# Local attention in a fused eight-stage kernel: values projected once, half-tiles paired in ScalarE's evictions, key blocks of half the queries in reverse order

## Chip, cores and metric

One core of one Trainium2 chip runs the whole program. The metric is device time in microseconds of one execution, median of the runs. The engines named below are TensorE (PE), VectorE (DVE), ScalarE (ACT), GpSimd (POOL) and SyncE (SP); each runs its own queue in order, and they meet at semaphores.

## What is computed

The reference is a chain of eight stages on x of 8 sequences of 512 tokens with 128 features; each adds its result to x. The change lies in the fourth, a local attention of depth 2. Cut to what matters:

```python
def shift_token(t):                       # half of the features come from the token before
    t1, t2 = jnp.split(t, 2, axis=-1)
    t2 = jnp.pad(t2, ((0, 0), (1, 0), (0, 0)))[:, :-1]
    return jnp.concatenate([t1, t2], axis=-1)

def local_attention(q, k, v):             # HEADS 8, DIM_HEAD 64, WINDOW 64
    ...
    bk, bv = (look_around(bk), look_around(bv))     # the window before, then the own window: 128 keys
    sim = jnp.einsum('bhwid,bhwjd->bhwij', bq, bk)
    mask = (i < j) | (i > j + WINDOW) | (j == -1)
    sim = jnp.where(mask, -jnp.finfo(sim.dtype).max, sim)
    attn = jax.nn.softmax(sim, axis=-1)
    out = jnp.einsum('bhwij,bhwjd->bhwid', attn, bv)

def _layer(x, ...):
    q, k, v = jnp.split(shift_token(x) @ wqkv, 3, axis=-1)
    q, k = rotary_xpos(l2norm(q) * qs, l2norm(k) * ksc)
    x = x + local_attention(q, k, v) @ wo
    ...                                   # then a gated feed-forward part
```

## The kernel before

`l1_ffn` runs two layers, and in each `local_attention` (line 1956) and then `geglu`. `local_attention` works on tiles of 128 tokens, four in a sequence (`TPS`), 32 in all (`N`). The tokens lie along the columns of `h` (features on partitions, the shift already made by POOL in `shifted`, with a pad of 64 columns ahead). The loop over `at` runs 37 times; in one step each engine does its part of several tiles at different ages:

- PE: `project` q and k of tile `at` (line 2058, from `h` and `w` into a bank of `ps_m`), `scores` of tile `at - 2`, `project` v and vo of tile `at`, `turn_p` (two groups of four transposes of the weights p) of tile `at - 3`, `turn` of q and k of tile `at - 1` (four transposes each), after each fourth tile `output` (eight passes), and `weigh` of tile `at - 3`, 32 matmuls of weights and values into `ps_o`.
- ACT: `square` of q and k, `take_o`, `take_v("v")`, `exps` of tile `at - 2` for even heads, `take_v("vo")`, `exps` for odd heads, `take_turned` of q and of k.
- DVE: `total` of q and k (sums of squares), `maxima` (line 2226, then the bias, 2229), `products` of q and of k with the rotary tables (2219), `take_p` twice (2240), `inverse`, and `add_y` (2246) after `output`.
- POOL: `scale` of p, `rnorm`, `rotate` of q and k, and `shifted` for a later sequence.

Each 64 queries see 128 keys. For the upper half of a tile (`u = 1`) these are the tokens of the tile itself. For the lower half they are the last 64 tokens before the tile and its first 64. So values are projected twice: `v` from the tile's own 128 columns, and `vo` from 128 columns that begin 64 earlier (line 2056). `v` and `vo` lie in one tile, `VRING` 4 deep, and `weigh` picks one by `1 - u`. In `scores` the keys of either half are 128 neighbouring columns of `kT` (line 2073). The band mask is put into PSUM first, by a matmul with the identity (line 2067).

The eight results per step that go through `ps_m` share five banks in turn. `order` (line 2023) lists the tasks in PE's order, `where` gives each its bank and its turn, and a task waits until the one five places ahead of it has been taken out (`fill_wait`, `take_wait`, semaphores `filled` and `emptied`). With eight tasks a step the second group of p waits for the bank of q, which DVE frees after `products("q")`, and qT for that of k.

Of the kernel before, what the change touches and what calls it, by code (L numbers as in the profile page):

```python
# [13 lines left out]
P = 128  # L14
NSEQ = 8
SEQ = 512
TPS = SEQ // P
# [22 lines left out]
def at_least(engine, sem, n):  # L40

    if n > 0:
        engine.wait_ge(sem, n)
# [1912 lines left out]
def local_attention(nc, yT, c, t, layer):  # L1956

    H, D, WINDOW = 8, 64, 64
    PAIRS = H // 2
    INNER = H * D  # L1960
    PAD = WINDOW
    N = NT
    BANKS, VRING, QRING = 5, 4, 3
    with ExitStack() as ctx:
# [14 lines left out]
        kT = ph.sb("kT", [P, 2, PAIRS, PAD + SEQ])  # L1979
        v = ph.sb("v", [P, VRING, 2, INNER])  # L1980
        nm, bias, s, r = (ph.sb(n, [P, 2, 2, PAIRS]) for n in ("nm", "bias", "s", "r"))
# [12 lines left out]
        with nc.Block() as block:  # L1994
# [15 lines left out]
            @block.vector  # L2010
            def _(dve):
                dve.memset(half[:], -0.5)
                dve.memset(kT[:], 0.0)
                dve.wait_ge(loaded, 16 * 6)
                for qt in range(TPS):
                    dve.tensor_tensor(tables[:, qt], tables[:, qt], scales[:].unsqueeze(2).to_broadcast([P, 2, 2, D]), ALU.mult)
# [7 lines left out]
        for at in range(N + 5):  # L2024
            order += [(kind, at - late) for kind, late in (("q", 0), ("k", 0), ("v", 0), ("vo", 0), ("pe0", 3), ("pe1", 3), ("qT", 1), ("kT", 1))
                      if 0 <= at - late < N]
            if at >= 4 and (at - 4) % TPS == TPS - 1:
                order.append(("y", (at - 4) // TPS))
# [20 lines left out]
        def _(pe):  # L2049
            def project(kind, n):  # L2050
                b, qt = divmod(n, TPS)
                task = (kind, n)
                if kind == "q" and qt == 0:
                    pe.wait_ge(h_ready, b + 1)
                ps = fill_wait(pe, task)
                first = qt * P + (0 if kind == "vo" else PAD)
                part = {"q": 0, "k": 1, "v": 2, "vo": 2}[kind]
                mm = pe.matmul(ps, h[:, b % 2, first:first + P], w[:, part * INNER:(part + 1) * INNER], start=True, stop=True)  # L2058
                mm.then_inc(full(task), 1)

            def scores(n):
# [7 lines left out]
                for i in range(PAIRS):  # L2069
                    for u in range(2):  # L2070
                        for e in range(2):
                            rows = slice(64 * e, 64 * e + 64)
                            first = qt * P + 64 * u
                            mm = pe.matmul(ps_s[64 * u:64 * u + 64, e, i, :], qT[rows, n % QRING, i, 64 * u:64 * u + 64],
                                           kT[rows, b % 2, i, first:first + P], start=False, stop=True, skip_group_check=True,
                                           tile_position=(64 * e, 64 * u))
# [20 lines left out]
            def weigh(n):  # L2097
                pe.wait_ge(pT_ready, 2 * (n + 1))
                pe.wait_ge(v_ready, 2 * (n + 1))
                at_least(pe, o_taken, n)  # L2100
                for i in range(PAIRS):
                    for u in range(2):
                        for e in range(2):
                            head = 2 * i + e
                            mm = pe.matmul(ps_o[64 * e:64 * e + 64, i, 64 * u:64 * u + 64], v[:, n % VRING, 1 - u, head * D:(head + 1) * D],
                                           pT[:, n % 2, e, i, 64 * u:64 * u + 64], start=True, stop=True, tile_position=(0, 64 * e))
                mm.then_inc(pv_done, 1)
# [9 lines left out]
            for at in range(N + 5):  # L2117
# [5 lines left out]
                if live(at):  # L2123
                    project("v", at)
                    project("vo", at)
                if live(at - 3):
# [11 lines left out]
        def _(act):  # L2138
# [5 lines left out]

            def take_v(kind, n):
                task = (kind, n)
                ps = take_wait(act, task)
                at_least(act, pv_done, n - VRING + 1)
                act.copy(v[:, n % VRING, 0 if kind == "v" else 1, :], ps).then_inc(v_ready, 1)
                act.drain().then_inc(free(task), 1)  # L2150
# [33 lines left out]
            for at in range(N + 5):  # L2184
# [3 lines left out]
                if live(at - 4):  # L2188
                    take_o(at - 4)
                if live(at):  # L2190
                    take_v("v", at)
                if live(at - 2):
                    exps(at - 2, 0)
                if live(at):
                    take_v("vo", at)
                if live(at - 2):
# [70 lines left out]
        def _(pool):  # L2267
            def shifted(b):
                y = cols(yT, b)
                if b >= 2:  # L2270
                    bank, nth = where["vo", TPS * (b - 1) - 1]
                    pool.wait_ge(filled[bank], nth + 1)
# [168 lines left out]
def constants():  # L2441
# [25 lines left out]
    inside = (jj >= i64) & (jj <= i64 + 64)  # L2467
    band = np.stack([np.where(m, 0, -1e30) for m in (inside, inside & ((np.arange(P) >= 64)[:, None] | (jj >= 64)))], 1)
    sel32 = np.zeros((3, 32, 16, P), np.float32)
    sel32[:, np.arange(32)[:, None], np.arange(32)[:, None] // 2, np.arange(32)[:, None] % 2 * 64 + np.arange(64)] = 1  # L2470
# [80 lines left out]
```

## Time and profile before

| | before |
|---|---|
| median of 3 runs | 3819.42 us (3817.58 to 3830.89) |
| the profiled execution, its own time | 3811.48 us |
| its span, first to last instruction | 3809.7 us |
| mean granted clock of TensorE | 0.862 |
| busy share of the span | PE 76%, DVE 55%, ACT 46%, POOL 31% |
| local attention, both layers | 1331 to 1712 us and 1848 to 2232 us of the span |

The page of the profile gives the shares over all stages; what one stage is worth is read from that stage alone. In the rows further down, times are microseconds from the start of the span; a duration of a matmul includes the modelled end of its pipeline, so two starts tell more than a start and an end. The clock is given as the granted share of TensorE's full speed.

### The profile page before, as it was taken

To read this page: it belongs to the slowest core of one execution; us is meant where nothing else is said; L and a number is where in the kernel's file an instruction comes from. 1 tells how busy PE (TensorE), PEld (TensorE's weight loads), DVE (VectorE), ACT (ScalarE), POOL (GpSimd) and SP (SyncE) were. 2 spreads that over 40 slices of the span, in tenths; PEclk is the share of its full clock that TensorE was granted. 3 is DMA by queue.
4 is the path that set the end of the run, shared out by engine and by line. 5 is a ranking of instruction groups with operands and counts; after the bars stand their busy time and mean duration, and the time that the engine had idled before them with its cause. 6 is when DMAs were issued, how large, how long until landed. Compare 5 with 4: busy or idle time off the path is not lost. (4 is left out here: it accounts for less than half of the span.)

```text
span 3809.7 us, 48847 instructions
## 1 busy us (share of the span) xinstructions
PE 2879.6 (76%) x15668; PEld 1375.4 (36%) x15668; DVE 2108.0 (55%) x3822; ACT 1768.5 (46%) x3765; POOL 1172.8 (31%) x1105
## 2 busy tenths in 40 slices
PE   5767677646888688876788867548999499986688
PEld 2447671121222244442344433333444022222333
DVE  3455636734677266652466633445555388872577
ACT  4422245541565566654476753431223157776222
POOL 0023232312343288860488810132000433300000
PEclk8878887775798899998899988868999579998799
DMA  1033000004221000000000000000000312200000
GB/s 37 0 58 59 0 3 0 0 9 75 50 55 27 20 1 2 2 2 6 19 2 2 1 7 0 5 26 1 0 0 0 59 45 47 49 17 0 21 0 22
DMA packets 87297, 69.51 MB, mean 18 GB/s; under 512 B 42936, under 2 KB 80592, under 8 KB 86832
## 3 DMA queue, kind: packets, MB, share of 16 engines
q1 hardware_dynamic: 87088, 66.93, 8.5%
q8 instruction: 106, 1.74, 0.2%
q14 instruction: 103, 0.84, 0.1%
HBM read 47.51 MB, written 19.40 MB: 18 GB/s over the span
## 5 line engine op out<-in xcount | busy, mean ns | idle before, releaser
L1192 DVE TENSOR_REDUCE l3a_mx<-l3a_psa 128x1 f32<-128x512 f32 x512 | 320.3, 684 | 106.8 <-PE l3a_psa L1041 103.3
L1131 ACT ACTIVATE l3a_pt<-l3a_pss 128x512 f32<-128x512 f32 x512 | 270.4, 600 | 88.5 <-PE l3a_pss L1051 84.4
L1189 DVE CUSTOM_DVE_ANT_0 l1a_psa<-l1a_psa,l1a_maskw 128x384 f32<-128x384 f32 (+3 forms) x512 | 238.8, 520 | 128.1 <-PE l1a_psa L1041 126.2
L2058 PE MATMUL l1l_psm<-l1l_w,l1l_h 128*128 128x512 f32 x512 | 261.9, 636 | 36.3 <-POOLq L2275 33.8
L1131 ACT ACTIVATE l1a_pt<-l1a_pss 128x256 f32<-128x256 f32 (+3 forms) x512 | 189.7, 447 | 150.7 <-PE l1a_pss L1051 147.7
L2160 ACT ACTIVATE l1l_p<-l1l_pss,l1l_bias,l1l_rn 128x128 f32<-128x128 f32 x512 | 227.4, 454 | 32.7 <-DVE l1l_bias L2229 14.1
L1626 ACT ACTIVATE l2fx_sg<-l2fx_psa 128x512 f32<-128x512 f32 (+1 forms) x136 | 81.2, 597 | 244.0 <-PE l2fx_psa L1571 243.9
L2282 POOL TENSOR_TENSOR l1l_rn<-l1l_ss,l1l_half 128x16 f32<-128x16 f32 x64 | 187.1, 2924 | 9.7 <-issue 9.1
L2294 POOL TENSOR_TENSOR l1l_turnable<-l1l_prod 128x256 f32<-128x256 f32 x256 | 180.2, 725 | 31.1 <-issue 30.6
L2209 DVE TENSOR_REDUCE l1l_ss<-l1l_sq 128x8 f32<-128x512 f32 x128 | 87.4, 685 | 156.2 <-ACT l1l_sq L2143 155.8
L1041 PE MATMUL l3a_psa<-l3a_kst,l3a_qst 48*128 48x512 bf16 x512 | 145.6, 423 | 30.9 <-DMA l3a_kst<-l3a_scratch 24.3
L2219 DVE TENSOR_TENSOR l1l_prod<-l1l_psm,l1l_tables 128x1024 f32<-128x1024 f32 x128 | 156.7, 1224 | 16.1 <-issue 13.0
L1041 PE MATMUL l1a_psa<-l1a_kst,l1a_qst 48*128 48x384 bf16 (+3 forms) x512 | 127.3, 359 | 35.7 <-DMA l1a_kst<-l1a_scratch 24.5
L1673 DVE TENSOR_TENSOR l2fx_lt<-l2fx_sg,l2fx_psb 128x512 f32<-128x512 f32 x128 | 88.0, 687 | 116.8 <-PE l2fx_psb L1571 113.8
L1226 POOL TENSOR_SCALAR_AFFINE_SELECT l1a_pt<-l1a_pt 128x512 f32<-128x512 f32 x128 | 81.1, 634 | 227.3 <-ACT l1a_pt L1131 224.7
L1051 PE MATMUL l3a_pss<-l3a_qst,l3a_kst 50*128 50x512 bf16 x512 | 125.8, 394 | 23.3 <-ACT l3a_pt L1131 23.2
L1066 PE MATMUL l3a_pso<-l3a_pt,l3a_v 128*32 128x512 f32 x1024 | 137.7, 611 | 0.0
L1051 PE MATMUL l1a_pss<-l1a_qst,l1a_kst 50*128 50x256 bf16 (+3 forms) x512 | 112.7, 337 | 32.6 <-ACT l1a_pt L1131 25.7
L1593 PE MATMUL l2fx_pso<-l2fx_gated,l2f_wo 128*128 128x512 f32 x256 | 132.1, 596 | 2.6 <-DVE l2fx_gated L1680 2.6
L2306 POOL TENSOR_TENSOR l1l_p<-l1l_p,l1l_r 128x1024 f32<-128x1024 f32 x64 | 121.3, 1895 | 40.1 <-DVE l1l_r L2234 29.5
L2058 PEld LDWEIGHTS l1l_psm<-l1l_w,l1l_h 128*128 128x128 f32 x512 | 89.4, 194 | 121.3 <-issue 75.7
L1016 POOL MEMSET l3a_kst<- 128x12288 bf16 x1 | 10.3, 10342 | 371.7 <-POOLq L50 371.7
(530 smaller groups left out, 6571.3 us busy)
## 6 DMA issues: line engine op xcount, KB each, us to landing
l1a_scratch<-l1a_parts SPq DMA_DIRECT2D x8, 768.0 KB, 3.5
l1a_qst<-l1a_scratch SPq DMA_DIRECT2D x96, 64.0 KB
l1a_kst<-l1a_scratch SPq DMA_DIRECT2D x96, 64.0 KB
l3a_scratch<-l3a_parts SPq DMA_DIRECT2D x8, 768.0 KB, 3.3
l3a_qst<-l3a_scratch SPq DMA_DIRECT2D x96, 64.0 KB
l3a_kst<-l3a_scratch SPq DMA_DIRECT2D x96, 64.0 KB
l0t_w<-in_L_attn_toeplitz SPq DMA_DIRECT2D x32, 80.0 KB, 2.1
l_a_scratch<-l0d_tt SPq DMA_DIRECT2D x1, 2048.0 KB, 6.3
```

The lines of the kernel that those rows point to most:

```text
L1041: pe.matmul(ps_a[:, (n * G + g) % RING, 0:width(qt)], qst[rows, s % NSTACK, i, qt * P:(qt + 1) * P], kst[rows, s % NSTACK, i, 0:width(qt)] ...
L1051: pe.matmul(ps_s[:, (n * G + g) % RING, q_from(kt):SEQ], kst[rows, s % NSTACK, i, kt * P:(kt + 1) * P], qst[rows, s % NSTACK, i, q_from(kt ...
L1066: mm = pe.matmul(ps_o[32 * g:32 * (g + 1), q_from(kt):SEQ], v[:, s % 2, kt, half * G + g, e, :, :].rearrange("p a d -> p (a d)"), pt[:, n ...
L1131: act.activation(pt[:, n % NPT, g, q_from(kt):SEQ], ps_s[:, (n * G + g) % RING, q_from(kt):SEQ], ACT.Exp, scale=SCALE).then_inc(exped, 1)
L1189: dve.tensor_tensor_reduce(ps_a[:, (n * G + g) % RING, 0:wd], ps_a[:, (n * G + g) % RING, 0:wd], maskw[:, SEQ - wd:], 1.0, -3e38, ALU.add, ...
L1192: dve.tensor_reduce(of, ps_a[:, (n * G + g) % RING, 0:wd], AX.X, ALU.max).then_inc(a_taken, 1)
L1593: pe.matmul(ps_o[:, r, :], O, gated[0:m, n % NBUF, :], start=(u == 0), stop=(u == NU - 1 and not more)).then_inc(out_done, 1)
L2058: mm = pe.matmul(ps, h[:, b % 2, first:first + P], w[:, part * INNER:(part + 1) * INNER], start=True, stop=True)
L2160: act.activation(p[:, n % 2, e, i, :], ps_s[:, e, i, :], ACT.Exp, bias=bias[:, n % 2, e, i:i + 1], scale=rn[:, n % 4, 2 * i + e:2 * i + e ...
L2219: dve.tensor_tensor(prod[:, which].rearrange("p a (h d) -> p a h d", d=D), ps.unsqueeze(1).to_broadcast([P, 2, H, D]), tables[:, qt, which ...
L2282: pool.tensor_tensor(rn[:, n % 4], ss[:, n % 4], half[:], ALU.pow).then_inc(rn_ready, 1)
L2294: tt = pool.tensor_tensor(out[:, :, u, :], straight[:, :, u, :], crossed[:, :, 1 - u, :], ALU.add)
```

## The change

Values are projected once per tile, as `v`. `vo`, the values as the lower half of the queries needs them, is put together by ScalarE from the same PSUM bank: the first 64 tokens of a tile go to partitions 0 to 63 of this tile's `vo`, the last 64 to partitions 64 to 127 of the next tile's. So in `vo` the own half comes first and the earlier half second; the keys of the lower queries are read in the same order (two blocks of 64, reversed), and the mask is rolled by 64 for these queries. On ScalarE the copies of a tile's values (one of 128 partitions and two of 64) now stand together between the two groups of exponentials. The ring of values gets one place more, the list of tasks loses `vo`, and POOL's wait and PE's wait for values follow.

```diff
     N = NT
-    BANKS, VRING, QRING = 5, 4, 3
+    BANKS, VRING, QRING = 5, 5, 3
     with ExitStack() as ctx:
...
         kT = ph.sb("kT", [P, 2, PAIRS, PAD + SEQ])
-        v = ph.sb("v", [P, VRING, 2, INNER])
+        v, vo = ph.sb("v", [P, VRING, INNER]), ph.sb("vo", [P, VRING, INNER])
         nm, bias, s, r = (ph.sb(n, [P, 2, 2, PAIRS]) for n in ("nm", "bias", "s", "r"))
...
                 dve.memset(kT[:], 0.0)
+                dve.memset(vo[:, 0], 0.0)
                 dve.wait_ge(loaded, 16 * 6)
...
         for at in range(N + 5):
-            order += [(kind, at - late) for kind, late in (("q", 0), ("k", 0), ("v", 0), ("vo", 0), ("pe0", 3), ("pe1", 3), ("qT", 1), ("kT", 1))
+            order += [(kind, at - late) for kind, late in (("q", 0), ("k", 0), ("v", 0), ("pe0", 3), ("pe1", 3), ("qT", 1), ("kT", 1))
                       if 0 <= at - late < N]
...
                 ps = fill_wait(pe, task)
-                first = qt * P + (0 if kind == "vo" else PAD)
-                part = {"q": 0, "k": 1, "v": 2, "vo": 2}[kind]
+                first = qt * P + PAD
+                part = {"q": 0, "k": 1, "v": 2}[kind]
                 mm = pe.matmul(ps, h[:, b % 2, first:first + P], w[:, part * INNER:(part + 1) * INNER], start=True, stop=True)
...
                             first = qt * P + 64 * u
-                            mm = pe.matmul(ps_s[64 * u:64 * u + 64, e, i, :], qT[rows, n % QRING, i, 64 * u:64 * u + 64],
-                                           kT[rows, b % 2, i, first:first + P], start=False, stop=True, skip_group_check=True,
+                            keys = kT[rows, b % 2, i, first:first + P].rearrange("p (s k) -> p s k", s=2)
+                            mm = pe.matmul(ps_s[64 * u:64 * u + 64, e, i, :].rearrange("p (s k) -> p s k", s=2), qT[rows, n % QRING, i, 64 * u:64 * u + 64],
+                                           keys if u else keys[:, ::-1, :], start=False, stop=True, skip_group_check=True,
                                            tile_position=(64 * e, 64 * u))
...
                 pe.wait_ge(pT_ready, 2 * (n + 1))
-                pe.wait_ge(v_ready, 2 * (n + 1))
+                pe.wait_ge(v_ready, n + 1)
                 at_least(pe, o_taken, n)
...
                             head = 2 * i + e
-                            mm = pe.matmul(ps_o[64 * e:64 * e + 64, i, 64 * u:64 * u + 64], v[:, n % VRING, 1 - u, head * D:(head + 1) * D],
+                            mm = pe.matmul(ps_o[64 * e:64 * e + 64, i, 64 * u:64 * u + 64], (v if u else vo)[:, n % VRING, head * D:(head + 1) * D],
                                            pT[:, n % 2, e, i, 64 * u:64 * u + 64], start=True, stop=True, tile_position=(0, 64 * e))
...
                     project("v", at)
-                    project("vo", at)
                 if live(at - 3):
...
 
-            def take_v(kind, n):
-                task = (kind, n)
+            def take_v(n):
+                task = ("v", n)
                 ps = take_wait(act, task)
-                at_least(act, pv_done, n - VRING + 1)
-                act.copy(v[:, n % VRING, 0 if kind == "v" else 1, :], ps).then_inc(v_ready, 1)
+                at_least(act, pv_done, n - VRING + 2)
+                act.copy(v[:, n % VRING, :], ps)
+                act.copy(vo[0:64, n % VRING, :], ps[0:64, :]).then_inc(v_ready, 1)
+                act.copy(vo[64:P, (n + 1) % VRING, :], ps[64:P, :])
                 act.drain().then_inc(free(task), 1)
...
                     take_o(at - 4)
-                if live(at):
-                    take_v("v", at)
                 if live(at - 2):
...
                 if live(at):
-                    take_v("vo", at)
+                    take_v(at)
                 if live(at - 2):
...
                 if b >= 2:
-                    bank, nth = where["vo", TPS * (b - 1) - 1]
+                    bank, nth = where["v", TPS * (b - 1) - 1]
                     pool.wait_ge(filled[bank], nth + 1)
...
     band = np.stack([np.where(m, 0, -1e30) for m in (inside, inside & ((np.arange(P) >= 64)[:, None] | (jj >= 64)))], 1)
+    band[:64] = np.roll(band[:64], 64, 2)
     sel32 = np.zeros((3, 32, 16, P), np.float32)
```

## Rows read from the trace of the kernel before

**Rows 1.** Busy us (instructions) by engine, then clock: first layer's steady part.

```profile
1381.50:1672.90 291.40, 243.88 (x2389) 143.79 (x2389) 179.40 (x240) 201.49 (x598) 239.04 (x220) 1.00 0.01 1
```

**Rows 2.** Instructions in order of time (start, us), one step: DVE, PE.

```profile
1508.89 1.23 DVE L2226 TENSOR_REDUCE l1l_nm<-l1l_pss 128x8 f32<-128x1024 f32 x1 [0.21 <-PE l1l_pss L2074]
...
1510.20 0.17 DVE L2229 TENSOR_TENSOR l1l_bias<-l1l_nm,l1l_rn 128x8 f32<-128x8 f32 x1
...
1510.55 0.60 PE L2085 MATMUL l1l_psm<-main_ident,l1l_p 128*128 128x128 f32 x4
...
1511.63 0.66 PE L2085 MATMUL l1l_psm<-main_ident,l1l_p 128*128 128x128 f32 x4 [0.48 <-DVEq L2221]
...
1513.15 1.06 PE L2094 MATMUL l1l_psm<-main_ident,l1l_turnable 128*128 128x128 f32 x8 [0.86 <-DVEq L2221]
...
1514.80 1.15 PE L2105 MATMUL l1l_pso<-l1l_pT,l1l_v 128*64 128x64 f32 x32 [0.59 <-DVE l1l_pT L2240]
...
1515.88 1.98 PE L2058 MATMUL l1l_psm<-l1l_w,l1l_h 128*128 128x512 f32 x4
...
1517.70 0.59 PE L2067 MATMUL l1l_pss<-l1l_band,l1l_identb 128*128 128x512 bf16 x2
...
1518.23 1.10 PE L2074 MATMUL l1l_pss<-l1l_kT,l1l_qT 64*64 64x128 f32 x32
...
1519.43 1.22 DVE L2226 TENSOR_REDUCE l1l_nm<-l1l_pss 128x8 f32<-128x1024 f32 x1 [0.21 <-PE l1l_pss L2074]
```

**Rows 3.** The same view, ScalarE in the same step.

```profile
1509.89 0.58 ACT L2149 COPY l1l_v<-l1l_psm 128x512 f32<-128x512 f32 x1 [1.45 <-PE l1l_psm L2058]
...
1510.66 0.46 ACT L2160 ACTIVATE l1l_p<-l1l_pss,l1l_bias,l1l_rn 128x128 f32<-128x128 f32 x1 [0.19 <-issue]
...
1512.68 0.58 ACT L2149 COPY l1l_v<-l1l_psm 128x512 f32<-128x512 f32 x1 [0.15 <-issue]
...
1513.38 0.46 ACT L2160 ACTIVATE l1l_p<-l1l_pss,l1l_bias,l1l_rn 128x128 f32<-128x128 f32 x1
...
1515.40 0.59 ACT L2170 COPY l1l_qT<-l1l_psm 128x512 f32<-128x512 f32 x1 [0.15 <-issue]
...
1516.15 0.59 ACT L2173 COPY l1l_kT<-l1l_psm 128x512 f32<-128x512 f32 x1 [0.16 <-issue]
...
1517.05 0.60 ACT L2143 ACTIVATE l1l_sq<-l1l_psm 128x512 f32<-128x512 f32 x1 [0.31 <-PE l1l_psm L2058]
```

**Rows 4.** The same view, an early step: the squares don't wait for PE.

```profile
1357.85 0.58 ACT L2173 COPY l1l_kT<-l1l_psm 128x512 f32<-128x512 f32 x1
...
1358.60 1.08 ACT L2143 ACTIVATE l1l_sq<-l1l_psm 128x512 f32<-128x512 f32 x2 [0.17 <-issue]
...
1360.67 1.22 DVE L2226 TENSOR_REDUCE l1l_nm<-l1l_pss 128x8 f32<-128x1024 f32 x1 [0.16 <-PE l1l_pss L2074]
```

**Rows 5.** Groups by line, ScalarE: a copy of 96 partitions (busy, mean ns).

```profile
L1886 ACT COPY l2g_maskT<-l2g_pst 96x512 f32<-96x512 f32 x8 | 4.5, 584 | 10.7 <-PE l2g_pst L1898 10.6
```

**Rows 6.** In order of time, PE in first steps of the first layer.

```profile
1345.19 2.92 PE L2058 MATMUL l1l_psm<-l1l_w,l1l_h 128*128 128x512 f32 x4
...
1374.16 0.66 PE L2085 MATMUL l1l_psm<-main_ident,l1l_p 128*128 128x128 f32 x4 [0.87 <-POOLq L2307]
...
1375.32 0.66 PE L2085 MATMUL l1l_psm<-main_ident,l1l_p 128*128 128x128 f32 x4 [0.50 <-DVEq L2221]
...
1376.84 1.94 PE L2094 MATMUL l1l_psm<-main_ident,l1l_turnable 128*128 128x128 f32 x8 [0.86 <-DVEq L2221]
...
1378.71 1.74 PE L2105 MATMUL l1l_pso<-l1l_pT,l1l_v 128*64 128x64 f32 x32
```

**Rows 7.** Busy time by stretch, first steps of the first layer.

```profile
1356.10:1359.50 3.40, 2.88 (x9) 0.47 (x7) 0.47 (x2) 3.03 (x9) 2.88 (x5) 0.51 0.00 0
...
1376.60:1380.00 3.40, 3.16 (x32) 2.86 (x34) 1.63 (x4) 3.03 (x11) 2.92 (x4) 0.50 0.02 5
```

**Rows 8.** Instructions in order of time, PE: the output projection after a fourth tile.

```profile
1410.16 3.60 PE L2114 MATMUL l1l_psm<-l1l_oT,l1l_wo 128*128 128x512 f32 x8
```

## Prediction

> **What bounds the kernel now.** The chain of waits from the last instruction holds only the store of the result, so the stage was read by itself. I took the busy times by stretch first: the local attention, twice, takes about a fifth of the span, and in its steady part no engine is full; PE and POOL are busy for 244 and 239 of 291 us, ScalarE for 201, and TensorE's granted clock is 1.00, its level of 2.4 GHz [rows 1]. So a chain of waits sets the pace, not an engine. Then I took one step (one tile of 128 tokens) in order of time. Let M be the start of the row maxima on VectorE. One step runs from M at 1508.89 to M at 1519.43, 10.54 us [rows 2]. The reader should follow the chain there: maxima, VectorE's products and its two copies of the turned weights until PE can weigh the values 5.91 us after M; the 32 matmuls of `weigh`, 1.08 us to the next start; the projections of q and k, 1.82; the band and the scores until the next maxima, 1.73. That is 5.91 + 1.08 + 1.82 + 1.73 = 10.54 us, all of the step. The projections of v and vo, which the change is about, stand on PE behind the scores and are not in this chain.
>
> ScalarE runs a second chain beside it [rows 3]: first copy of values at 1509.89, four exponentials from 1510.66, second copy at 1512.68, four exponentials from 1513.38, the copies of qT and kT, the next square at 1517.05. That square waits for PE, so this chain has little slack (0.90 us from kT to the square, where 0.75 do without a wait [rows 4]).
>
> **The change, part by part.** Its own time: the profiled execution took 3811.48 us (span 3809.7 and 1.8 around it), 7.9 below the median of 3819.42. The differences below are put on either. Two layers have 28 steps each with all parts running, of which 7 end with the output projection: 42 plain steps and 14 output steps.
>
> Projection of vo removed. Two passes on PE go in each step. The four passes of q and k take 1.82 us until the next matmul [rows 2], so this is some 0.9 us of PE, 0.9 x 64 = 58 us in all, and none of it is on the chain: it lay beside the maxima and the products. Value on the path: zero, with a gain of up to 0.9 in each of the first four steps of a layer (7 us in all) as the other end. I take zero, since the step's chain does not go through it.
>
> ScalarE's evictions. Two copies become three, two of them of 64 partitions. No row has a 64-partition copy of 512 elements out of PSUM; the nearest is 96 partitions, 584 ns [rows 5], against 0.58 us for the full 128 [rows 3], so a half costs a whole one (bounds: nothing extra, if a half took half, to 0.6 us more; I take the whole one). Back to back, without a drain, two instructions of this kind start 1.08 - 0.60 = 0.48 us apart [rows 4]. All three now stand between the two groups of exponentials, so the first group no longer waits for a copy and can start when the bias is written, 1.48 us after M [rows 2], where it now starts 1.77 after M [rows 3]. New ScalarE chain from M: 1.48 to the exponentials; 2.02 for them; 0.48 + 0.48 + 0.70 for the three copies and the drain; 2.02; 0.75 for qT [rows 3]; 0.75 for kT; then 2.07 from the square to the maxima where the second square doesn't wait for PE [rows 4]. Sum 10.75 us, 0.21 over today's 10.54. So ScalarE's chain becomes the longer one, by little: 42 x 0.21 = 9 us.
>
> Output steps. The output projection now waits for the bank that the three copies free: 1.48 + 2.02 + 0.48 + 0.48 + 0.59 = 5.05 us after M and a drain. Today it stands behind eight transposes that start 4.26 after M and take 1.06 [rows 2], so it starts at about the same time. Cost nothing; if the drain is long, 0.2 us x 14 = 3.
>
> Fewer bank turns. Seven uses of five banks in a step, not eight: the transposes of p no longer wait for a bank; qT waits for the bank of q, kT for that of k. The bank of q is free at M + 2.74, where the second transpose of p gets it now, that of k at M + 4.26 [rows 2]. `weigh` still waits for VectorE's second copy, so its start stays at M + 5.91. Value zero on the path.
>
> Reversed key blocks, mask rolled by half. Same matmuls, same columns. No row has a moving operand read in blocks of reverse order: bounds 0 to the doubling of the scores (1.10 us [rows 2]); I take zero, as each run of 64 keys stays contiguous. VRING 5, the memset of vo (under 0.7 us per layer, beside the loads) and the changed waits of POOL and PE for values cost nothing: the waits are for work of an earlier step.
>
> **What the removed work was good for.** This carries the forecast. PE's idle time between the transposes and `weigh` is now 0.48 + 0.86 + 0.59 = 1.93 us a step, and the clock stays at 1.00 [rows 1, 2]. In one early step the same sequence had 0.87 + 0.50 + 0.86 = 2.23 us of gaps, and the clock was at 0.50, that is 1.2 GHz, right behind them [rows 6, 7]; eight transposes then took 1.94 us against 1.06, `weigh` 1.74 against 1.15 [rows 2, 6]. After the change the first group of p comes two passes (0.9 us) earlier than its M + 1.66 of today, the second follows without a wait, some 0.4 us later, and ends near M + 1.8; then qT at 2.74 (0.66 long, as a group of four today), kT at 4.26 (0.66), `weigh` at 5.91. Gaps: 0.9 + 0.9 + 1.0 = 2.8 us, more than where the clock fell. So I expect it to fall in most steps, just ahead of `weigh`, where PE's chain has only 0.21 us to spare.
>
> Price of one fall: `weigh` alone slow adds 1.74 - 1.15 = 0.59 us; the four projections take 2.92 against 1.98, 0.94 [rows 2, 6]. The low stretch of the rows is 3.4 us at half speed [rows 7], so a fall that lies wholly over `weigh`, projections and scores costs 1.7. Bounds 0.59 and 1.7; I take `weigh` and the projections, 1.53. Of the first four steps that turn q and k, three had a low stretch (1345.19, 1356.1, 1376.6 [rows 6, 7]); I take three in four. Plain steps: 0.75 x 1.53 + 0.25 x 0.21 = 1.20 us, x 42 = 50. In output steps the 3.60 us of output matmuls [rows 8] come sooner and shorten the idle stretch; I take a fall in every second one, at 1.7, as all behind it is PE: 0.85 x 14 = 12. Sum 62 us.
>
> The Trainium skill (TensorE: Matmul & The Clock Gate, section HAM oscillation) names one long idle gap as what re-throttles the engine; the changed step has only short ones, and by that rule the clock would stay full and the time would be that of the first rival below. Against it stands [rows 6]: a fall with no gap above 0.87 us. The same page's section A second HAM failure mode has the clock fall from short idles between groups of matmuls; the rows agree with that one.
>
> **The rivals.** (a) The clock stays at 2.4 GHz: no step without vo has been seen, and PE's gaps in the steady step are already near those of the fall without one. Then only ScalarE's chain counts: +9 us, 3828, within 0.5%, so not slower. It decides if the granted clock is 1.00 through the steady part. For it: the clock of 1.00 over 291 us with gaps of 0.5 to 0.9. Against: the fall at 2.23 us of gaps.
> (b) Half copies take half the time and the clock holds: the three copies cost as much as two, ScalarE's chain falls under PE's 10.54 and nothing changes: 3819. With a gain in the first steps 3812, still no step of 0.5%. [rows 5] speaks against it.
> (c) The reversed blocks are read at half speed: the scores add 1.1 us to PE's chain, 10.54 + 1.1 = 11.64, 1.1 x 56 = 62 us, 3881 without any fall. Told apart by the duration of the score matmuls.
> (d) Falls as in the forecast, but each over the whole of `weigh`, projections and scores in every step: 56 x 1.7 = 95 us, 3915.
>
> **How the numbers follow.** Forecast: 3819.4 + 62 = 3881 us (3874 on the profiled execution). Chances: falls as forecast 0.64, (d) 0.06, (c) 0.05, (a) 0.20, (b) 0.05. What a measurement can tell from no change is about 0.5%, 19 us. Falls at their cheap end, 0.59 in three of four steps and none in output steps, give 42 x (0.44 + 0.05) = 21 us, just over it. So slower by over 0.5%: 0.73; within: 0.23; faster: 0.04, which would need a shorter chain through PE and VectorE, and no edit shortens it. The range runs from 3827, which takes in (a), to 3912, just under (d).
>
> **What would show it.** Granted clock in the steady part under 0.95 with low stretches at `weigh`: the forecast; 1.00: (a). M to M of 10.7 to 10.8 in steps without a low stretch: ScalarE's chain. Three value copies of 0.58 us, 0.48 apart, after the first four exponentials. Score matmuls 1.10 us in total: no (c). Idle ahead of qT, kT and `weigh` of about 0.9, 0.9 and 1.0. Wrong would be: a step shorter than 10.5 us, PE waiting for ScalarE's bank in output steps, or a lower clock that lies only over work that nobody waits for.

## Result and the profile after

The changed kernel takes 3912.72 us (median of 4 runs, 3909.30 to 3913.92) against 3825.15 us for the kernel before in the same comparison: a ratio of 1.0227, 95% interval 1.0207 to 1.0248. It is slower by 87.6 us; the forecast was 62. The profiled execution took 3912.98 us (span 3911.3). First the page of the changed kernel: busy times, the clock in 40 slices, and the groups of `exps` (L2163) and of the projections (L2059; busy, mean ns, idle before). The two lines of the same groups from the page of the kernel before stand behind it.

```profile
PE 2920.9 (75%) x15540; PEld 1398.5 (36%) x15540; DVE 2105.7 (54%) x3824; ACT 1800.2 (46%) x3829; POOL 1173.8 (30%) x1105
...
PEclk8888887765887888877888878877999669998799
...
L2163 ACT ACTIVATE l1l_p<-l1l_pss,l1l_bias,l1l_rn 128x128 f32<-128x128 f32 x512 | 228.0, 454 | 143.0 <-DVE l1l_bias L2230 135.9
L2059 PE MATMUL l1l_psm<-l1l_w,l1l_h 128*128 128x512 f32 x384 | 248.4, 767 | 34.9 <-POOLq L2276 33.2
```

```profile
L2058 PE MATMUL l1l_psm<-l1l_w,l1l_h 128*128 128x512 f32 x512 | 261.9, 636 | 36.3 <-POOLq L2275 33.8
...
L2160 ACT ACTIVATE l1l_p<-l1l_pss,l1l_bias,l1l_rn 128x128 f32<-128x128 f32 x512 | 227.4, 454 | 32.7 <-DVE l1l_bias L2229 14.1
```

PE has fewer matmuls, and its 384 projection passes take 767 ns each, where 512 took 636. ScalarE, ahead of the exponentials, waits 136 us in all for VectorE's bias, before 14: a copy of values was moved from there, and the exponentials can't start before the bias. The next view gives busy times by stretch for the same 291 us as [rows 1], then two low stretches (columns as in [rows 1]: busy and count of PE, PEld, DVE, ACT, POOL, then clock).

```profile
1381.50:1672.90 291.40, 228.54 (x2058) 135.39 (x2059) 156.91 (x211) 188.30 (x550) 211.59 (x195) 0.87 0.01 1
...
1499.20:1502.65 3.45, 3.45 (x33) 2.30 (x29) 0.20 (x1) 2.13 (x7) 3.11 (x3) 0.51 0.00 0
1458.30:1465.10 6.80, 6.10 (x40) 3.50 (x39) 2.10 (x4) 4.38 (x13) 4.79 (x5) 0.50 0.00 0
```

The clock was 1.00 before and is 0.87 now. There are two kinds of low stretch at 0.5 (1.2 GHz), each called a fall below: one of some 3.4 us, as in [rows 7], and one of 6.8. How they lie on the step is seen in order of time. The maxima on VectorE mark the steps, 12.14, 13.05, 15.12, 10.95 and 12.14 us long:

```profile
1441.72 1.22 DVE L2227 TENSOR_REDUCE l1l_nm<-l1l_pss 128x8 f32<-128x1024 f32 x1 [0.21 <-issue]
...
1453.86 1.23 DVE L2227 TENSOR_REDUCE l1l_nm<-l1l_pss 128x8 f32<-128x1024 f32 x1 [0.21 <-PE l1l_pss L2076]
...
1466.91 1.22 DVE L2227 TENSOR_REDUCE l1l_nm<-l1l_pss 128x8 f32<-128x1024 f32 x1 [0.21 <-PE l1l_pss L2076]
...
1482.03 1.23 DVE L2227 TENSOR_REDUCE l1l_nm<-l1l_pss 128x8 f32<-128x1024 f32 x1 [0.21 <-PE l1l_pss L2076]
...
1492.98 1.23 DVE L2227 TENSOR_REDUCE l1l_nm<-l1l_pss 128x8 f32<-128x1024 f32 x1 [0.21 <-issue]
...
1505.12 1.23 DVE L2227 TENSOR_REDUCE l1l_nm<-l1l_pss 128x8 f32<-128x1024 f32 x1 [0.21 <-PE l1l_pss L2076]
```

And PE in two of these steps, the one of 13.05 us and the output step behind it, then parts of the last one:

```profile
1454.66 1.04 PE L2087 MATMUL l1l_psm<-main_ident,l1l_p 128*128 128x128 f32 x8
1456.69 0.63 PE L2096 MATMUL l1l_psm<-main_ident,l1l_turnable 128*128 128x128 f32 x4 [1.00 <-DVEq L2222]
1458.12 0.96 PE L2096 MATMUL l1l_psm<-main_ident,l1l_turnable 128*128 128x128 f32 x4 [0.80 <-DVEq L2222]
1459.78 0.48 PE L2107 MATMUL l1l_pso<-l1l_pT,l1l_vo 128*64 128x64 f32 x4 [0.70 <-DVE l1l_pT L2241]
...
1461.68 3.67 PE L2059 MATMUL l1l_psm<-l1l_w,l1l_h 128*128 128x512 f32 x4
1465.18 0.60 PE L2068 MATMUL l1l_pss<-l1l_band,l1l_identb 128*128 128x512 bf16 x2
1465.71 1.10 PE L2076 MATMUL l1l_pss<-l1l_kT,l1l_qT 64*64 64x128 f32 x32
...
1472.28 5.19 PE L2116 MATMUL l1l_psm<-l1l_oT,l1l_wo 128*128 128x512 f32 x8 [0.48 <-ACTq L2153]
1477.40 0.34 PE L2107 MATMUL l1l_pso<-l1l_pT,l1l_vo 128*64 128x64 f32 x4
...
1495.81 0.63 PE L2096 MATMUL l1l_psm<-main_ident,l1l_turnable 128*128 128x128 f32 x4 [1.41 <-DVEq L2222]
...
1498.89 0.34 PE L2107 MATMUL l1l_pso<-l1l_pT,l1l_vo 128*64 128x64 f32 x4 [1.02 <-DVE l1l_pT L2241]
...
1500.55 3.01 PE L2059 MATMUL l1l_psm<-l1l_w,l1l_h 128*128 128x512 f32 x4
1503.39 0.59 PE L2068 MATMUL l1l_pss<-l1l_band,l1l_identb 128*128 128x512 bf16 x2
```

`weigh` still starts 5.92 us after the maxima (1459.78 - 1453.86). From there to the projections it takes 1.90 us, where [rows 2] have 1.08, and the projections take 3.50 to the band, where [rows 2] have 1.82: together 2.50 more, and 10.54 + 2.50 = 13.04 is the step. In the last step shown the fall begins inside `weigh`: 1.66 and 2.84, 1.60 more, a step of 12.14. The output's eight passes, partly at the low clock, take 5.19 us, where [rows 8] have 3.60. PE's idle time ahead of qT, kT and `weigh` is 1.00, 0.80 and up to 1.03 us (2.83 in all, before 1.93 [rows 2]; the third is shorter, 0.70 in the first step shown, where the clock fell ahead of it), and behind a step without a fall the first is 1.41 (3.23 in all). ScalarE in the last of these steps:

```profile
1494.49 0.46 ACT L2163 ACTIVATE l1l_p<-l1l_pss,l1l_bias,l1l_rn 128x128 f32<-128x128 f32 x1 [2.06 <-DVE l1l_bias L2230]
...
1496.51 0.59 ACT L2150 COPY l1l_v<-l1l_psm 128x512 f32<-128x512 f32 x1 [0.15 <-issue]
1496.99 0.58 ACT L2151 COPY l1l_vo<-l1l_psm 64x512 f32<-64x512 f32 x1
1497.60 0.58 ACT L2152 COPY l1l_vo<-l1l_psm 64x512 f32<-64x512 f32 x1
1498.28 0.46 ACT L2163 ACTIVATE l1l_p<-l1l_pss,l1l_bias,l1l_rn 128x128 f32<-128x128 f32 x1
...
1500.31 0.59 ACT L2173 COPY l1l_qT<-l1l_psm 128x512 f32<-128x512 f32 x1 [0.15 <-issue]
1501.06 0.59 ACT L2176 COPY l1l_kT<-l1l_psm 128x512 f32<-128x512 f32 x1 [0.16 <-issue]
1502.66 0.60 ACT L2144 ACTIVATE l1l_sq<-l1l_psm 128x512 f32<-128x512 f32 x1 [1.01 <-PE l1l_psm L2059]
```

A copy of 64 partitions takes 0.58 us, as long as one of 128. In this step ScalarE then waits 1.01 us for PE's slow projections.

**The sum.** From the first maxima of a layer to its last, both layers, the attention took 346.1 + 344.5 = 690.6 us before and 392.0 + 388.8 = 780.8 after: 90.1 of the 101.6 us between the two spans. The rest lies elsewhere (7.0 ahead of the first maxima, 4.5 between the layers and behind them), in stages which move by some 10 to 15 us from run to run: the first maxima start between 1350.2 and 1365.0 us in the runs below. So the experiments are read twice, by the ratio of the whole kernel and by this attention time. Of 38 plain steps from each layer's fifth on, the mean went from 10.56 to 12.24 us, that of 12 output steps from 13.35 to 14.83. For the 42 plain and 14 output steps of both layers that makes 42 x 1.68 + 14 x 1.48 = 91 us.

### The profile page after: what moved, and what is told of

Read it like the earlier page. It is cut to its first block and busy times, and to the rows that moved or that the text cites. A ratio compares the mean times of both kernels' runs of the same rounds, so it can differ in the third digit from the quotient of the medians.

```text
span 3911.3 us, 48537 instructions
## 1 busy us (share of the span) xinstructions
PE 2920.9 (75%) x15540; PEld 1398.5 (36%) x15540; DVE 2105.7 (54%) x3824; ACT 1800.2 (46%) x3829; POOL 1173.8 (30%) x1105
## 5 line engine op out<-in xcount | busy, mean ns | idle before, releaser
L2163 ACT ACTIVATE l1l_p<-l1l_pss,l1l_bias,l1l_rn 128x128 f32<-128x128 f32 x512 | 228.0, 454 | 143.0 <-DVE l1l_bias L2230 135.9
L2059 PE MATMUL l1l_psm<-l1l_w,l1l_h 128*128 128x512 f32 x384 | 248.4, 767 | 34.9 <-POOLq L2276 33.2
L2096 PE MATMUL l1l_psm<-main_ident,l1l_turnable 128*128 128x128 f32 x512 | 84.7, 291 | 118.5 <-DVEq L2222 108.8
L2144 ACT ACTIVATE l1l_sq<-l1l_psm 128x512 f32<-128x512 f32 x128 | 74.8, 597 | 121.5 <-PE l1l_psm L2059 117.5
```

The lines of the kernel that those rows point to most:

```text
L2163: act.activation(p[:, n % 2, e, i, :], ps_s[:, e, i, :], ACT.Exp, bias=bias[:, n % 2, e, i:i + 1], scale=rn[:, n % 4, 2 * i + e:2 * i + e ...
```

## Experiments

Theory: PE's missing passes let the clock fall, and that is nearly the whole loss. Rivals: the third copy on ScalarE and the new order of copies and banks cost by themselves; the reversed key blocks cost. All diffs are against the changed kernel unless it says before. The table sums up; idle is PE's named idle time in a plain step behind a step without a fall, clock that of the two attention stretches.

| run | ratio to before | 95% | attention, us over before | clock | idle, us |
|---|---|---|---|---|---|
| changed kernel | 1.0227 | 1.0207-1.0248 | +90.1 | 0.86, 0.87 | 3.23 |
| v_twice | 1.0101 | 1.0071-1.0131 | +40.3 | 0.96, 0.96 | 2.36 |
| kT_twice | 1.0104 | 1.0075-1.0132 | +40.2 | 0.95, 0.95 | 2.79 |
| qkT_twice | 1.0070 | 1.0044-1.0096 | +25.6 | 0.98, 0.99 | 2.35 |
| all_twice | 1.0061 | 1.0039-1.0083 | +23.3 | 1.00, 0.98 | 1.92 |
| two_copies | 1.0157 | 1.0111-1.0204 | +54.9 | 0.88, 0.92 | 2.83 |
| two_copies_v_twice | 1.0013 | 0.9997-1.0030 | +3.3 | 0.98, 0.98 | 1.83 |
| vo_thin_before | 1.0057 | 1.0041-1.0072 | +22.3 | 0.95, 0.94 | 2.62 |
| qk_early_after | 1.0118 | 1.0080-1.0156 | +37.9 | 0.95, 0.95 | 3.07 |
| late_after_vk2 | 1.0004 | 0.9988-1.0021 | -4.7 | 1.00, 1.00 | |
| late_qk_after | 1.0001 | 0.9980-1.0022 | -4.7 | 0.95, 0.95 | |
| qk_early_before | 0.9931 | 0.9905-0.9956 | -17.6 | 0.98, 0.99 | |
| late_qk_before | 0.9920 | 0.9890-0.9950 | -39.1 | 0.98, 0.98 | |

### Work that nobody needs, put back into PE's gaps

```diff
-                mm = pe.matmul(ps, h[...], w[...], start=True, stop=True)
+                for _ in range(2 if kind == "v" else 1):
+                    mm = pe.matmul(ps, h[...], w[...], start=True, stop=True)
```

> The changed kernel with one edit: PE runs the projection of v twice in a row into the same bank, so that PE's work ahead of the turned weights is again what it was before the change; copies, banks, reversed keys stay as changed. Theory (the missing passes let the granted clock fall in the attention's steps, and that is the whole loss): the clock is 1.00 in the steady part, a plain step takes about 10.5 to 10.75 us (ScalarE's chain of three copies), and the whole kernel 3815 to 3840 us. Rival 1 (the loss comes from the three copies and the new order of the banks, the clock only follows from PE's waits): the two passes more change nothing, 3900 to 3920 us. Rival 2 (the reversed keys): the same, 3900 to 3920 us, with score matmuls longer than 1.10 us a step.

3861.67 us. The stretch of [rows 1] shows clock 0.96:

```profile
1381.50:1672.90 291.40, 242.10 (x2280) 141.76 (x2281) 166.81 (x226) 199.62 (x585) 225.74 (x209) 0.96 0.01 1
```

More than half of the loss goes with two passes of useless work a step, so neither rival can be the whole cause. But the theory missed as well: 12 of 38 plain steps still have a short fall (12.1 to 12.5 us), and the steps without one take 10.93, not 10.5 to 10.75.

```diff
-                for i in range(PAIRS):
-                    mm = pe.transpose(ps[...], turnable[:, n % 2, which, ...], c["ident"][:])
+                for _ in range(2 if kind == "kT" else 1):
+                    for i in range(PAIRS):
+                        mm = pe.transpose(ps[...], turnable[:, n % 2, which, ...], c["ident"][:])
```

> The changed kernel with one edit: the four transposes of the k tile are done twice, so that the idle time of PE just ahead of weigh is filled by about 0.66 us of work; the projection of v stays single. ScalarE copies the turned k only some 2 us later, so nothing should wait for the second pass. Theory (idle time of PE between its groups lets the clock fall, wherever in the step it lies): PE's idle time in a step goes from about 2.5 to 1.8 us, under the 1.93 us of the kernel before, the clock stays at or near 1.00 and the kernel takes 3815 to 3850 us. Rival 1 (the place matters: it is the time between the scores and the turned weights that must be filled): little changes, 3890 to 3920 us. Rival 2 (the loss has nothing to do with PE's idle time): 3905 to 3925 us.

3861.55 us, as good as v_twice, from another gap: the gap ahead of `weigh` went from 1.03 to 0.59 us. It is above the theory's 3815 to 3850, and far under both rivals. Falls are rarer here and cheaper: 9 of 38 plain steps have one. Three of these take 13.4 to 13.7 us; in the other six, of 11.5 to 11.6, a low stretch of 3.4 us begins 4.6 to 4.9 us after the maxima and is over before most of the projections run. Such a step, from its maxima at 1586.92 on, and in it the low stretch:

```profile
1586.92:1598.44 11.52, 9.16 (x93) 6.29 (x92) 6.74 (x9) 8.23 (x24) 8.94 (x9) 0.85 0.01 1
1591.67:1595.08 3.41, 3.25 (x39) 2.73 (x38) 1.11 (x3) 2.99 (x11) 2.82 (x5) 0.50 0.02 5
```

Four of 12 output steps have a fall (15.0 to 15.4). Then both edits together:

> The changed kernel with both fillers at once: the projection of v twice, and the transposes of the k tile twice. Each filler alone left one fall of the clock in about four steps. Theory (two separate losses: falls of the clock, and ScalarE's third copy, which makes the step without a fall 10.93 instead of 10.54 us, 42 x 0.39 + 14 x 0.26 = 20 us): the clock stays at 1.00, no step of 12 us or more but those with an output, and the kernel takes 3835 to 3845 us, that is 0.5% over the kernel before. Rival (a part of the falls comes from the new order of copies and banks and can't be filled): falls remain in one of four steps, 3855 to 3865 us.

3842.67 us, and the stretch at full clock:

```profile
1381.50:1672.90 291.40, 248.04 (x2430) 150.59 (x2430) 170.98 (x232) 204.86 (x608) 232.13 (x215) 1.00 0.01 1
```

From each layer's fifth step on, 33 of 38 plain steps take 10.9 us, and all output steps 13.6 to 13.9; one fall is left. 0.6% remains. So the changed kernel loses some 67 us to falls (90.1 - 23.3) and some 20 to steps that are longer at full clock. Last, the transposes of q and of k twice, v once:

> The changed kernel with the transposes of both the q and the k tile done twice, the projection of v single: the second and third of PE's three gaps in a step (0.80 and 1.03 us) are filled, the first (1.00 us, where the removed passes stood) stays open. Theory (what counts is the sum of PE's idle time in a step, wherever it lies): the sum falls from 2.8 to about 1.5 us, the clock stays at 1.00, what is left is ScalarE's third copy, 3835 to 3850 us. Rival (the gap that the removed passes left must itself be filled): falls stay in one step of four or more, 3858 to 3890 us.

3847.51 us, nearly as good, with the gap of the removed passes left open (1.39 us). The passes of vo were of use as any work would be, not by their place. One plain step of 38 and 3 of 12 output steps still have a fall.

### The third copy

```diff
-                act.copy(vo[0:64, n % VRING, :], ps[0:64, :]).then_inc(v_ready, 1)
-                act.copy(vo[64:P, (n + 1) % VRING, :], ps[64:P, :])
+                act.copy(vo[:, n % VRING, :], ps).then_inc(v_ready, 1)
```

> The changed kernel with two copies of all 128 partitions in place of the three (the third copy is left out, so half of the second value buffer holds the wrong tokens; the work of ScalarE is one copy of 0.58 us less in each step). Theory (PE's slow stretches set the step, ScalarE has slack): 3900 to 3915 us, the clock as in the changed kernel. Rival (ScalarE's third copy is what sets the step): 0.5 us a step over 56 steps less, about 3885 us, and down to 3850 us if the falls are its consequence.

3874.6 us, below the theory's 3900 and inside the rival's 3850 to 3885. Steps without a fall are back at 10.54 and 13.02 us (from 10.95 and 13.59), so the third copy does set them, which the expectation had denied; 22 of 38 plain steps still have a fall (12.1 to 13.6), which the rival can't explain. The attention is 35 us shorter than the changed kernel's (90.1 - 54.9), more than the 23 that all_twice puts on steps longer at full clock. From each layer's fifth step on, 27 of 50 steps have a fall, where 38 have one in the changed kernel. So the third copy has a part in the falls too: behind a step without a fall PE's first gap is mostly 1.00 to 1.04 us here, and 1.34 to 1.41 in the changed kernel. With PE's work restored too:

> The changed kernel with PE's work restored (projection of v twice) and with two copies of all 128 partitions in place of the three (the third is left out, so half of the second value buffer holds the wrong tokens). What is left of the change is the reversed key blocks, the new order of copies and banks, and the waits. Theory (the missing passes and the third copy are the whole loss): plain steps of 10.54, output steps of 13.0, 3810 to 3825 us. Rival 1 (reversed blocks, bank order or waits cost something too): 3830 us or more. Rival 2 (the clock still falls in one step of four, because all PE work now stands in fewer, longer groups): 3830 to 3845 us with low stretches at weigh.

3826.7 us, 1.7 above the expected range, but a ratio of 1.0013, not told from 1: plain steps of 10.5 to 10.9 us but for 2 of 38 (12.2), output steps of 13.0 to 13.4. What is left of the change here, reversed keys, bank order and waits, costs nothing that can be measured.

### The missing passes alone, on the kernel before

```diff
-                mm = pe.matmul(ps, h[...], w[:, part * INNER:(part + 1) * INNER], start=True, stop=True)
+                cols_n = 64 if kind == "vo" and n > 0 else INNER
+                mm = pe.matmul(ps[:, 0:cols_n], h[...], w[:, part * INNER:part * INNER + cols_n], start=True, stop=True)
```

> The kernel before with one edit: the second projection of values covers 64 columns, not 512, in every tile but the first (the other columns of the values hold what the bank held, which is wrong data). Everything else, the four copies, banks and waits, is as before. So this removes about seven eighths of 0.9 us of PE a step and nothing else. Theory (PE's missing work lets the clock fall): the clock falls in the steady part and the kernel takes 3880 to 3915 us, nearly the loss of the change. Rival (the rest of the change is what costs, not the missing passes): 3805 to 3825 us and a clock of 1.00.

3840.88 us. The clock falls (0.95 and 0.94), so the missing passes alone do it, but the loss is a quarter of the change's: 32 of 38 plain steps stay at 10.5 to 10.9, 6 take 13.3 to 13.6, and 2 of 12 output steps 15.0 and 15.4. The size expected was wrong. The missing passes alone cost 22 us of attention, the rest of the change with PE's passes restored 40 (v_twice), both together 90: by this sum some 28 us come only when the two meet. The kernel before, so thinned, keeps PE's first group of p apart from the second and idles 2.62 us a step, in gaps of 1.17, 0.86 and 0.59; the changed kernel idles 2.83 to 3.23, with 1.0 ahead of `weigh` where the clock has not yet fallen.

### The order on PE, and a kernel that beats both

```diff
-                if live(at):
+                if at == 0:
                     project("q", at)
                     project("k", at)
...
+                if live(at + 1):
+                    project("q", at + 1)
+                    project("k", at + 1)
                 if live(at - 3):
                     weigh(at - 3)
```

The edit on the changed kernel, then on the kernel before:

> The changed kernel with PE projecting q and k of the next tile ahead of weigh: the same PE work as in the changed kernel, its idle time ahead of weigh filled by work that has to be done anyway. Theory (the idle time between groups lets the clock fall; ScalarE's three copies then set the step at 10.93): falls in no more than one step of four, 3830 to 3865 us. Rival (less PE work in a step lets the clock fall wherever the gap lies): 3880 to 3915 us.

3861.03 us, in the theory's range, with more falls than the one step in four that it allowed: 7 of 12 output steps (15.0 to 15.3 us) and 8 of 38 plain steps. Those 8 are cheap, 11.2 to 12.0 us against 10.94.

> The kernel before with one edit: PE projects q and k of the next tile ahead of weigh, not behind it, so that these 1.82 us leave the chain from the row maxima through weigh to the next maxima and fill PE's wait for the turned weights. Theory (that chain sets the step of 10.54 us; beside it ScalarE's chain and GpSimd's, about 10.2 and 10.0 us, are close behind): 0.2 to 0.4 us a step less, 3795 to 3810 us. Rival (another chain is as long already): 3815 to 3825 us.

3790.06 us, ratio 0.9931, 5 us under the expected range. Plain steps are some 10.05 us (9.86 to 10.17, but for 4 of 38). GpSimd in its profile, in order of time, in a plain step:

```profile
1530.72 0.25 POOL L2283 TENSOR_SCALAR l1l_ss<-l1l_ss 128x16 f32<-128x16 f32 x1 [0.25 <-issue]
1531.12 2.92 POOL L2285 TENSOR_TENSOR l1l_rn<-l1l_ss,l1l_half 128x16 f32<-128x16 f32 x1 [0.15 <-issue]
1534.26 1.41 POOL L2297 TENSOR_TENSOR l1l_turnable<-l1l_prod 128x256 f32<-128x256 f32 x2 [0.22 <-issue]
1535.93 1.41 POOL L2297 TENSOR_TENSOR l1l_turnable<-l1l_prod 128x256 f32<-128x256 f32 x2 [0.26 <-issue]
1537.50 1.04 POOL L2302 TENSOR_TENSOR l1l_turnable<-l1l_turnable,l1l_rn 128x512 f32<-128x512 f32 x1 [0.16 <-issue]
1538.72 1.90 POOL L2309 TENSOR_TENSOR l1l_p<-l1l_p,l1l_r 128x1024 f32<-128x1024 f32 x1 [0.18 <-issue]
1540.87 0.25 POOL L2283 TENSOR_SCALAR l1l_ss<-l1l_ss 128x16 f32<-128x16 f32 x1 [0.25 <-issue]
```

GpSimd waits for no one there: it is the next bound, and 2.92 us of its 10.15 go into a power over 16 columns. In the output steps (13.2) PE's output still stands on the chain. The next edit moves `output` into the following step, behind the projection of v, in `order` too, and `add_y` behind `take_p`:

```diff
+            if at >= 5 and (at - 5) % TPS == TPS - 1:
+                order.append(("y", (at - 5) // TPS))
             order += [... ("pe0", 3), ("pe1", 3), ("qT", 1), ("kT", 1) ...]
-            if at >= 4 and (at - 4) % TPS == TPS - 1:
-                order.append(("y", (at - 4) // TPS))
```

On the changed kernel with both fillers, on the changed kernel with q and k early, and on the kernel before with q and k early (in these two, `weigh` stands ahead of q and k in a step with the output):

> A candidate: the changed kernel with both fillers, and the output projection moved from ahead of weigh in the fourth step to the next step, right behind the projection of v, where PE waits for VectorE anyway; its sum on VectorE moves behind the copies of the turned weights. Theory (in the output steps PE's 2.7 us stand on the chain, in the next step they lie in PE's idle time of some 2.5 us): the 14 output steps shrink from 13.6 to 11 us or so, 14 x 2.6 = 36 us less than with the fillers alone, 3798 to 3815 us, under the kernel before. Rival (the moved output pushes the transposes and so weigh back by as much): 3830 to 3845 us.

> The changed kernel with both edits of order of the candidate: q and k of the next tile ahead of weigh, the output projection in the next step behind the projection of v. Theory: ScalarE's chain of three copies sets plain steps at 10.93, GpSimd's is under it, output steps 11 to 11.6: 3795 to 3825 us if the clock holds; each step in four with a fall that is on the chain adds some 17 us. Against the same order on the kernel before it should be 30 us or more slower. Rival (the freed passes are worth something once the order lets PE use them): no more than 10 us slower than the same order on the kernel before.

> A candidate: the kernel before with two edits of order: PE projects q and k of the next tile ahead of weigh (alone this gave plain steps of 10.05 us and output steps of 13.2), and the output projection moves into the next step, behind the projections of values; in that step weigh stands ahead of q and k again, as the bank of the output comes free late. Theory (the output's 2.7 us then lie in PE's idle time, but push the transposes back by some 0.8 us): output steps of about 11.3 us in place of 13.2, 14 x 1.9 = 27 us less than with the first edit alone, 3760 to 3775 us. Rival (the pushed transposes and the later sum on VectorE cost as much as the move gives): 3785 to 3800 us.

3820.35, 3819.38 and 3788.89 us. The step with the output shrinks to 11.6, about 11.5 and 11.5 to 12.0 us. The first is 5 us above its expected range by the median; its attention is 28 us shorter than that of all_twice, where 36 were expected. In late_qk_after the clock is 0.95, yet its steps are as long as those of late_after_vk2 at 1.00: there the falls lie over work that nobody waits for. For the last, 3788.89 is above the expected 3760 to 3775. Its attention in the trace is 21 us shorter than that of qk_early_before, but the ratios don't differ (0.9920 and 0.9931, intervals overlap); the profiled execution lost the 21 us again in other stages. So the gain of 0.7% by the early projections is shown, what the moved output adds to the whole isn't. With the same order the change is 0.8% behind (1.0001 against 0.9920): it has no worth even where PE could use the passes.

## Why the prediction was right or wrong, point by point

**The bound and the chain.** Right. `weigh` starts 5.91 to 5.92 us after the maxima in 36 of 38 plain steps with the passes of vo and in 35 of 38 without (6.26 to 6.27 in the others); and those passes, taken off, gave nothing. The gain of up to 7 us in first steps didn't come (the first four steps of the first layer: 45.4 us, before 44.2).

**ScalarE's copies.** The mechanism was right, and so was the bound that was taken: half copies cost whole ones, which ends rival (b). The size was too low: a step at full clock takes 10.95 us, not 10.75. The copies with their drain took 1.77 us, not 1.66, and the other 0.09 is spread over the rest of the chain. In the sum it was put on one step in four alone (2 us); all_twice shows the price of longer steps when hardly one falls, 23 us with the output steps in it. That longer steps also leave PE more idle time, and so add to the falls (two_copies), was not in the prediction.

**Output steps, waits, banks, reversed keys.** The wait for the bank of v was put at zero with 0.2 us as its end. It is there, 0.48 us for ScalarE's drain, and an output step without a fall takes 13.59 instead of 13.32. That is 4 us in all; "PE waiting for ScalarE's bank" had been listed as what would be wrong, and it was. Reversed keys zero: right, the score matmuls take 1.10 us, and two_copies_v_twice leaves 3 us for all the rest. Rival (c) falls.

**The falls: that they come.** Right, and the three gaps were forecast at 0.9, 0.9 and 1.0 and came at 1.00, 0.80 and up to 1.03. That idle time lets the clock fall is shown by the runs that fill it, with useless or useful work, in three places, and by vo_thin_before, which makes falls by taking work off. The Trainium skill (TensorE: Matmul & The Clock Gate, section A second HAM failure mode) tells of such a swing of the clock from short idles between groups of matmuls, and the trace agrees: in the steps shown no gap of PE ahead of a fall is above 1.41 us. The Trainium skill (TensorE: Matmul & The Clock Gate, section HAM oscillation) has the clock fall behind one long idle gap; by that rule it would have stayed full, and the measurement, 0.87, decides.

**The falls: how often, and at what price.** Here the forecast of 62 us missed, by the size of two terms. "Three in four" plain steps was right: 27 of 38 (two more, of 11.4 us, have a fall that costs only 0.4). The price of 1.53 was not: the 27 steps have a mean of 12.74 us, 2.20 over 10.54. Twelve of them are short falls (12.1 to 12.5, +1.60 worked out above, close to 1.53); the other fifteen take 13.0 to 13.5, as their low stretch lasts 6.8 us and covers all of `weigh` and of the projections. The upper bound of 1.7 was taken from one stretch of 3.4 us in [rows 7] as if no longer one could be. And "a fall in every second" output step was too few: 9 of 12 take 15.0 to 15.3. By terms: plain steps +1.68 against 1.20, output steps +1.48 against 0.85, 42 x 0.48 + 14 x 0.63 = 29 us, which is the gap between 62 and 91. Rival (d), 95 us by falls of 1.7 in every step, came nearer in time, but by another sum: fewer falls, longer ones.

**The range.** Its upper end, 3912, stood on the bound of 1.7. The median of 3912.72 lies 0.7 us above that end; on the median of before that the forecast used, the ratio gives 3819.42 x 1.0227 = 3906, just inside. That the range nearly held is in part luck: its upper end came from rival (d), not from falls of 6.8 us.

**What stays open.** Which pattern of gaps makes a fall, and which one of 6.8 us. The sum of idle time sorts the runs only roughly: v_twice and qkT_twice have the same (2.36 and 2.35 us), and falls in 12 and in 1 of 38 plain steps, in none and in 3 of 12 output steps; qk_early_after has 3.07 in four pieces, and falls in 8 of 38 plain steps and 7 of 12 output steps. Why falls stay rare in the kernel before without most of vo's passes (vo_thin_before) is open too.

## What to carry to other kernels

Before work is taken off TensorE, look at what the engine does in the gaps: where it waits for others in each step, the work that is cut may have been what held its clock, and the loss falls on whatever stands next on the chain. Price a fall by every length of low stretch that the trace has, take it that one can follow another, and ask where in the step it lies: here a stretch of 3.4 us cost 0.4 to 0.7 us where it was over before most of the projections ran, and 1.6 where it lay on them. Where a gap is to be filled, fill it with work from the chain itself, here the next tile's projections, and look for the engine that then becomes the bound.

## What the runs showed of the hardware

In the steps of the changed kernel from each layer's fifth on, a low stretch of the clock came in two lengths, some 3.4 and 6.8 us, and no gap of PE was longer than 1.41 us. Transposes done twice, which took 0.43 us of idle time from each step, took some 50 us off the kernel. ScalarE needs 0.58 us for a copy of 512 columns out of PSUM whether it covers 64 or 128 partitions (0.48 to 0.61 us from start to start), and GpSimd 2.92 us for a power over 16 columns.
